# Two batches of a macaron block per core: batch 1's attention scores with the keys on the partitions, and two smaller shifts of work

## What was changed

Batch 1 is treated in two halves of 256 queries. "by_key" computes scores with 128 keys on the partitions and 256 queries in the free dimension, two key tiles to a PSUM bank. ScalarE copies them to SBUF ("key_scores"), VectorE takes maxima over the key tiles ("column_max"), TensorE turns that ("top"), VectorE reduces it to one maximum a query ("query_max"), and TensorE spreads it over all partitions ("level"). VectorE subtracts ("centre"), ScalarE makes the exponent and its high part, GpSimd the low part; these are the left operands of "weigh" as they stand. The four "prob" steps of batch 1 are gone. The sum of the probabilities comes from columns of ones behind the values (258 columns instead of 256 in two of three products). Norm 5 0 now stands behind weigh 1 3, and in VectorE's order statistics 5 1 stands behind norm_lo 5 0. The low part of chunk 17 goes from GpSimd to VectorE. Apart from this, ScalarE rounds both weights of chunk 0, and the first rotation waits for 2 of the 5 square sums, of which two stand later in ScalarE's order.

```diff
-    chunk 12, chunk 13, chunk 14, score 1 0, chunk 15, score 1 1, chunk 16, chunk 17, prob 1 0, score 1 2, weigh 1 0,
-    prob 1 1, score 1 3, weigh 1 1, prob 1 2, down 2 0, down 2 1, prob 1 3, weigh 1 2, norm 5 0, weigh 1 3, down 2 2,
+    chunk 12, chunk 13, chunk 14, by_key 1 0 0, by_key 1 0 1, chunk 15, top 1 0, by_key 1 1 0, level 1 0, by_key 1 1 1,
+    chunk 16, top 1 1, chunk 17, level 1 1, weigh 1 0, weigh 1 1, down 2 0, down 2 1, weigh 1 2, weigh 1 3, norm 5 0, down 2 2,
...
-    silu 9, silu 10, hidden_hi 8, norm_hi 2 0, norm_hi 2 1, weight_check 3, hidden_hi 9, silu 11, weight_check 4,
-    hidden_hi 10, hidden_hi 11, exp_table, rotated_hi 0 0, values_hi 0 0, values_hi 0 1, rotated_hi 0 1, exponent 0 0,
+    silu 9, silu 10, hidden_hi 8, norm_hi 2 0, norm_hi 2 1, hidden_hi 9, silu 11,
+    hidden_hi 10, hidden_hi 11, weight_check 3, weight_check 4, exp_table, rotated_hi 0 0, values_hi 0 0, values_hi 0 1, rotated_hi 0 1, exponent 0 0,
...
-    rotated_hi 1 1, values_hi 1 1, tanh 13, hidden_hi 12, hidden_hi 13, tanh 14, tanh 15, hidden_hi 14, tanh 16,
-    exponent 1 0, exponent 1 1, tanh 17, prob_hi 1 0, hidden_hi 15, prob_hi 1 1, hidden_hi 16, exponent 1 2,
-    hidden_hi 17, exponent 1 3, prob_hi 1 2, normalise 5 0, prob_hi 1 3, silu_table, norm_hi 5 0,
+    rotated_hi 1 1, values_hi 1 1, tanh 13, hidden_hi 12, tanh 14, hidden_hi 13, key_scores 0 0, hidden_hi 14,
+    key_scores 0 1, tanh 15, key_scores 1 0, hidden_hi 15, key_exponent 0 0, key_exponent 0 1, key_hi 0 0,
+    tanh 16, key_hi 0 1, key_scores 1 1, tanh 17, hidden_hi 16, key_exponent 1 0, key_hi 1 0, hidden_hi 17,
+    key_exponent 1 1, key_hi 1 1, silu_table, normalise 5 0, norm_hi 5 0,
...
-    statistics 0 0, normalise_early 0 0, statistics 0 1, first_gate_hi, norm_lo 0 0, normalise_early 0 1, norm_lo 0 1,
+    statistics 0 0, normalise_early 0 0, statistics 0 1, norm_lo 0 0, normalise_early 0 1, norm_lo 0 1,
...
-    values_lo 1 1, opening 14, hidden 14, opening 15, row_max 1 0, hidden 15, row_max 1 1, opening 16, opening 17,
-    hidden 16, prob_lo 1 0, hidden 17, attended 1 0, row_max 1 2, prob_lo 1 1, row_max 1 3, total, attended 1 1,
-    statistics 5 0, fed 2 0, prob_lo 1 2, fed 2 1, attended 1 2, prob_lo 1 3, norm_lo 5 0, attended 1 3,
+    values_lo 1 1, opening 14, hidden 14, column_max 0, opening 15, query_max 0, hidden 15, centre 0 0, centre 0 1,
+    column_max 1, query_max 1, opening 16, hidden 16, centre 1 0, opening 17, hidden 17, attended 1 0, centre 1 1, total,
+    hidden_lo 17, attended 1 1, statistics 5 0, fed 2 0, fed 2 1, attended 1 2, attended 1 3, norm_lo 5 0,
...
-    hidden_lo 16, hidden_lo 17, inverse_std 5 0, inverse_std 5 1, hidden_lo 20, hidden_lo 21, hidden_lo 23
+    key_lo 0 0, key_lo 0 1, hidden_lo 16, key_lo 1 0, key_lo 1 1, inverse_std 5 0, inverse_std 5 1, hidden_lo 20, hidden_lo 21, hidden_lo 23
...
+        scratch = gate_up_int[:].rearrange("p h w c k -> p (h w c k)").bitcast(F32)
+        centred_scores = [scratch[:, s * 1024:(s + 1) * 1024].rearrange("p (j c) -> p j c", j=HALF_BANKS) for s in range(2)]
+        pair_top = scratch[:, 2048:2560]
+        key_top = [scratch[:, 2560 + s * HALF_TOKENS:2560 + (s + 1) * HALF_TOKENS] for s in range(2)]
+        key_hi, key_lo = ([part[1][:, HALF_BANKS * s:HALF_BANKS * (s + 1)] for s in range(2)] for part in (hid_hi, hid_lo))
...
+                def key_lo_half(half, j):
+                    wait(key_hi_ready, HALF_BANKS * half + j + 1, KEY_HALVES)
+                    nc.gpsimd.tensor_tensor(key_lo[half][:, j], centred_scores[half][:, j], key_hi[half][:, j].bitcast(F32),
+                                            ALU.subtract).then_inc(key_lo_ready, 1)
...
-                sides = slice(UP if h == 0 else GATE, UP + 1)
-                nc.scalar.activation(gate_up_hi[:, h, sides], gate_up_low[:, h, sides], ACT.Copy).then_inc(gate_up_ready, 1)
+                nc.scalar.activation(gate_up_hi[:, h], gate_up_low[:, h], ACT.Copy).then_inc(gate_up_ready, 1)
...
+                    if run == 0 and (b, w) == (0, Q):
+                        act.wait_ge(squared, CHECKS)
...
+                def key_scores(half, j):
+                    wait(score_ready, TILES * BY_KEY + HALF_BANKS * half + j + 1, SCORES)
+                    if j == 1:
+                        wait(pair_top_ready, half + 1, 2)
+                    nc.scalar.activation(centred_scores[half][:, j], att_ps[j][:], ACT.Copy).then_inc(key_scores_ready, 1)
+                def key_exponent(half, j):
+                    wait(centred, HALF_BANKS * half + j + 1, KEY_HALVES)
+                    nc.scalar.activation(centred_scores[half][:, j], centred_scores[half][:, j], ACT.Exp,
+                                         scale=D ** -0.5).then_inc(key_exp_ready, 1)
+                def key_hi_half(half, j):
+                    wait(key_exp_ready, HALF_BANKS * half + j + 1, KEY_HALVES)
+                    nc.scalar.activation(key_hi[half][:, j], centred_scores[half][:, j], ACT.Copy).then_inc(key_hi_ready, 1)
...
-                            dve.wait_ge(squared, CHECKS)
+                            dve.wait_ge(squared, DOWN_CHECKS)
...
+                def column_max(half):
+                    wait(score_ready, TILES * BY_KEY + HALF_BANKS * (half + 1), SCORES)
+                    wait(key_scores_ready, HALF_BANKS * half + 1, KEY_HALVES)
+                    reuse(key_top_ready, half, 2)
+                    nc.vector.tensor_tensor(pair_top, centred_scores[half][:, 0], att_ps[1][:], ALU.max).then_inc(pair_top_ready, 1)
+                    wait(pair_top_ready, half + 1, 2)
+                    nc.vector.tensor_tensor(key_top[half], pair_top[:, 0:HALF_TOKENS], pair_top[:, HALF_TOKENS:], ALU.max).then_inc(key_top_ready, 1)
+                def query_max(half):
+                    wait(top_turned, half + 1, 2)
+                    nc.vector.tensor_reduce(query_top[:, HALF_TILES * half:HALF_TILES * (half + 1)],
+                                            turn_ps[:, 0:HALF_TOKENS].rearrange("p (u k) -> p u k", k=P), AX_X, ALU.max).then_inc(query_top_ready, 1)
+                def centre(half, j):
+                    wait(level_ready, half + 1, 2)
+                    wait(key_scores_ready, HALF_BANKS * half + j + 1, KEY_HALVES)
+                    scores = centred_scores[half][:, j].rearrange("p (k q) -> p k q", k=2)
+                    level = turn_ps[:, HALF_TOKENS:].unsqueeze(1).broadcast_to([P, 2, HALF_TOKENS])
+                    nc.vector.tensor_tensor(scores, scores, level, ALU.subtract).then_inc(centred, 1)
...
+                    if b == BY_KEY:
+                        nc.vector.reciprocal(prob_inv[:, t:t + 1], banks[BANK["weigh", b, t]][:, D:D + 1]).then_inc(inv_ready, 1)
...
-                    if run == 0 and (m, w) == (0, GATE):
-                        wait(first_gate_ready, 1, 1)
-                    elif run == 0 and m < CHUNKS:
+                    if run == 0 and m < CHUNKS:
...
+                def by_key(b, half, j):
+                    tokens = slice(half * HALF_TOKENS, (half + 1) * HALF_TOKENS)
+                    if half == 0:
+                        wait(v_lo_ready, 2 * b + j + 1, 2 * BATCHES)
+                    else:
+                        wait(key_scores_ready, j + 1, KEY_HALVES)
+                    for u in range(2):
+                        k = 2 * j + u
+                        scores = att_ps[j][:, u * HALF_TOKENS:(u + 1) * HALF_TOKENS]
+                        k_hi, k_lo = (part[:, K, :, k * P:(k + 1) * P] for part in (qk_hi, qk_lo))
+                        q_hi, q_lo = (part[:, Q, :, tokens] for part in (qk_hi, qk_lo))
+                        wait(qk_hi_ready, 2 * b + 2, 2 * BATCHES)
+                        products(scores, [(k_hi[:, c], q_hi[:, c]) for c in range(DC)], last=False)
+                        wait(q_lo_ready, b + 1, BATCHES)
+                        products(scores, [(k_hi[:, c], q_lo[:, c]) for c in range(DC)], first=False, last=False)
+                        wait(k_lo_ready, b + 1, BATCHES)
+                        last = products(scores, [(k_lo[:, c], q_hi[:, c]) for c in range(DC)], first=False)
+                    last.then_inc(score_ready, 1)
...
+                def top_turn(b, half):
+                    bank_free(("top", b, half))
+                    if half:
+                        wait(centred, HALF_BANKS, KEY_HALVES)
+                    wait(key_top_ready, half + 1, 2)
+                    for u in range(HALF_TILES):
+                        last = nc.tensor.transpose(turn_ps[:, u * P:(u + 1) * P], key_top[half][:, u * P:(u + 1) * P], ident[:])
+                    last.then_inc(top_turned, 1)
+                def level(b, half):
+                    wait(query_top_ready, half + 1, 2)
+                    for u in range(HALF_TILES):
+                        t = HALF_TILES * half + u
+                        last = nc.tensor.transpose(turn_ps[:, HALF_TOKENS + u * P:HALF_TOKENS + (u + 1) * P],
```

(79 more changed lines are left out.)

## What the kernel has to compute

```python
def ffn(x):                                   # weights: int32 in -127..127, scaled by 1/127
    return (silu(x @ w_gate.T) * (x @ w_up.T)) @ w_down.T
def attention(x):                             # one head of 256, 512 tokens a batch
    q, k = rope(x @ wq.T + bq), rope(x @ wk.T + bk)
    v = x @ wv.T + bv
    return softmax(q @ k.T / sqrt(256)) @ v
x = x + 0.5 * ffn(layernorm(x))               # x: (16, 512, 256) float32, hidden 768
x = x + attention(layernorm(x))
x = x + 0.5 * ffn(layernorm(x))
```

## Where the time went without the edit

| What | Value |
| --- | --- |
| Time, median of 3 runs | 128.66 us |
| The profiled execution: its own time, its span | 128.72 us, 126.9 us |
| TensorE matmul (PE) busy | 122.0 us, 96% of the span, 766 instructions |
| VectorE (DVE), ScalarE (ACT), GpSimd (POOL) busy | 86.8, 69.9, 62.2 us |
| PE's share of the chain that ended last | 87% (DVE 5%, DMA 5%) |
| Mean granted TensorE clock of the eight cores | 0.998 to 1.000 |
| One DVE product of 128x512 with PSUM (L676) | 685 ns |
| One ACT copy of 128x512 (L543; from PSUM, L524), one exponent (L564) | 632; 598; 688 ns |
| One POOL subtraction of 128x512 (L456) | 1298 ns |

### Profiler output for the unedited kernel

The page is one execution under the profiler, slowest core; times in us unless marked ns, Lnnn a source line. Parts: engine busy times, 40 slices in busy tenths (PEclk is TensorE's granted clock), DMA queues, the critical chain, the costliest instruction groups (busy, mean ns, idle before and its releaser), DMA issues.

```text
span 126.9 us, 2131 instructions; the slowest of 8 cores (126.3 to 126.9 us)
## 1 busy us (share of the span) xinstructions
PE 122.0 (96%) x766; PEld 110.3 (87%) x766; DVE 86.8 (68%) x224; ACT 69.9 (55%) x130; POOL 62.2 (49%) x67
## 2 busy tenths in 40 slices
PE   5979999999999999999999999999999999999991
PEld 5969888899887899889989898888899999988990
DVE  0586976157446957998899894989679586475431
ACT  4045997998689633227635355564737550386500
POOL 2220477897796598912004896379038202005420
DMA  3799999500000000000000000000000000040004
GB/s 114 213 225 313 278 153 274 212 4 0 0 0 3 5 0 0 0 0 5 0 0 0 0 3 0 5 0 0 0 0 0 5 0 0 0 165 5 0 10 165
DMA packets 3324, 6.84 MB, mean 54 GB/s; under 512 B 752, under 2 KB 1776, under 8 KB 3184
## 3 DMA queue, kind: packets, MB, share of 16 engines
q1 hardware_dynamic: 3312, 6.69, 18.3%
HBM read 5.64 MB, written 1.05 MB: 53 GB/s over the span
## 4 chain that ended last, share of the span: by engine, by line
PE 87%; DVE 5%; DMA 5%; SPq 0%; issue 0%
PE gate_ps L787 27%; PE up_ps L787 23%; PE att_ps L787 21%; PE out_ps L787 9%; DMA resid<-x 5%; PE att_ps L815 2%; PE turn_ps L958 2%; DVE qk_lo L712 2%; DVE bn L630 1%; PE turn_ps L787 1%; PE turn_ps L815 1%; DVE resid L687 1%; DVE v_lo L716 1%; PE up_ps L958 1%; PE up_ps L815 0%; PE gate_ps L815 0%
## 5 line engine op out<-in xcount | busy, mean ns | idle before, releaser
L456 POOL TENSOR_TENSOR hid_lo<-hid,hid_hi 128x512 fp32r<-128x512 f32 x21 | 27.1, 1298 | 23.6 <-ACT hid_hi L543 22.3
L443 POOL TENSOR_TENSOR rstd<-var_eps,minus_half 128x2 f32<-128x2 f32 x12 | 9.3, 776 | 30.9 <-DVE var_eps L636 30.9
L676 DVE TENSOR_TENSOR hid<-gated,up_ps 128x512 f32<-128x512 f32 x24 | 16.4, 685 | 10.9 <-ACT gated L535 8.5
L543 ACT ACTIVATE hid_hi<-hid 128x512 fp32r<-128x512 f32 x24 | 15.1, 632 | 4.9 <-DVE hid L676 4.9
L787 PE MATMUL gate_ps<-xt_hi,gate_up_hi 128*128 128x512 f32 (+1 forms) x56 | 16.0, 367 | 0.7 <-DVE gate_up_hi L759 0.7
L787 PE MATMUL gate_ps<-xt_lo,gate_up_hi 128*128 128x512 f32 (+1 forms) x56 | 15.7, 362 | 0.0
L787 PE MATMUL up_ps<-xt_lo,gate_up_hi 128*128 128x512 f32 (+1 forms) x56 | 15.5, 359 | 0.0
L787 PE MATMUL up_ps<-xt_hi,gate_up_hi 128*128 128x512 f32 (+1 forms) x56 | 15.5, 359 | 0.0
L535 ACT ACTIVATE gated<-gate_ps 128x512 f32<-128x512 f32 x18 | 10.6, 593 | 3.8 <-PE gate_ps L787 3.8
L787 PEld LDWEIGHTS gate_ps<-xt_lo,gate_up_hi 128*128 128x128 f32 x56 | 10.0, 188 | 1.7
L787 PEld LDWEIGHTS up_ps<-xt_hi,gate_up_hi 128*128 128x128 f32 x56 | 10.0, 188 | 1.6
(11 more groups left out here) (154 smaller groups left out, 339.3 us busy)
## 6 DMA issues: line engine op xcount, KB each, us to landing
gate_up_int<-gate_up SPq DMA_DIRECT2D x1, 1536.0 KB, 11.2
resid<-x SPq DMA_DIRECT2D x4, 256.0 KB, 5.7
gate_up_int<-gate_up_halves SPq DMA_DIRECT2D x6, 128.0 KB, 5.6
turned_qk<-down SPq DMA_DIRECT2D x1, 768.0 KB, 8.6
cross<-qkv SPq DMA_DIRECT2D x2, 256.0 KB, 9.3
rope_sb<-rope SPq DMA_DIRECT2D x1, 512.0 KB, 7.9
out<-resid SPq DMA_DIRECT2D x1, 512.0 KB, 2.7
out<-resid SPq DMA_DIRECT2D x1, 384.0 KB, 2.5
```

The lines of the kernel that those rows point to most:

```text
L443: nc.gpsimd.tensor_tensor(rstd[:, half], var_eps[:, half], minus_half[:], ALU.pow).then_inc(rstd_ready, 1)
L456: nc.gpsimd.tensor_tensor(hid_tile(hid_lo, m), hid[:, m % 3], hid_tile(hid_hi, m).bitcast(F32), ALU.subtract).then_inc(hid_lo_ready, 1)
L543: nc.scalar.activation(hid_tile(hid_hi, m), hid[:, m % 3], ACT.Copy).then_inc(hid_hi_ready, 1)
L676: nc.vector.tensor_tensor(hid[:, m % 3], gated[:, m % 2], up_ps[m % 2][:], ALU.mult).then_inc(hid_ready, 1)
```

## A guess before measuring

The prediction took TensorE, busy 96% of the span, to bound the kernel where the change acts. Its terms, -0.64 + 0.1 + 0.5 + 0.4 = +0.36 us, gave 129.0 us, range 128.1 to 129.9.

## On the chip

The kernel needs nearly the same time, 0.28% more.

The kernel takes 128.92 us (median of 22 runs, 128.66 to 129.47) against 128.62 us before on the same chips: a ratio of 1.0028 with a 95% interval of 1.0015 to 1.0041, so 0.3 us slower, clear of noise but less than half a per cent. A few executions were much slower than the rest of the same kernel (one of the 22 before took 143.10 us); the medians hold them, the ratios leave them out. The profiled execution took 129.21 us with a span of 127.4 us.

What follows compares the result with a forecast made beforehand.

Steps and rivals of the forecast that it cites:

- TensorE saves 0.64 us: Batch 1's attention on TensorE: four probability turns go (-1.76), eight small transposes come (+0.88), scores cost +0.24; net -0.64 us.
- The last norm waits 0.5 us: In the last norm, statistics 5 1 behind norm_lo 5 0 make about 4.3 us against TensorE's 3.8 of work: +0.5 us.
- Chunk 17's low part is late by 0.4 us: VectorE's queue up to hidden_lo 17 ends 0.3 to 0.5 us after down 2 0 wants it: +0.4 us.
- The earlier rotation gains nothing: At the first rotation, the key's low part waits behind down 1 1 and the statistics, so rotating earlier gains nothing.
- Chunk 0's weights on ScalarE cost 0.1 us: ScalarE's first rounding doubles in width, making xt_hi and the low part 0.2 us later; TensorE already waits there: +0.1 us.
- The way to slower that the prediction named: Batch 1's maximum-to-split queue on VectorE and ScalarE holds weigh another 0.6 us: 129.7 us; slower by over 0.5%: 0.30.

## Looking back

### Why the prediction was right in its sum and wrong in two of its steps

The prediction was 129.0 us, +0.36 us, and the kernel after took 128.92 against 128.62 us. The sum came out, but partly by luck: a gain of the earlier rotation that was put at nothing (about 0.35 us) cancelled a saving of TensorE that was put too high and waits that were put too low. It also called the change not measurable; over 22 runs it was (ratio 1.0028, 1.0015 to 1.0041).

The main cause of the loss is shown: batch 1's new form takes work off TensorE, but makes TensorE wait for VectorE at two places, inside the product down 2 0 and ahead of the last norm's second half. With only the earlier rotation put into the kernel before, it ran at a ratio of 0.9969; with the whole change at 1.0028. So the rest of the change costs 0.6%, about 0.75 us, and, on the eight cores of the profiled executions, 0.73 us from the start of chunk 0 to the end of TensorE's work. TensorE's way, the time from the start of one of its steps to that of another, is 0.69 us longer from batch 1's first score to the chunks behind the last norm: about 1.15 are waits, and about -0.45 is TensorE's net saving.

**TensorE saves 0.64 us: too large, it was about 0.45.** Four turns of 0.44 us went (-1.76) and eight transposes of 0.11 came (+0.88), as forecast. The scores cost 5.80 us against 5.50 (+0.30, forecast +0.24), and a chunk behind a small transpose is a little longer (0.93 or 0.94 us for its first four matmuls instead of 0.91). The net is what is left of the 0.69 us without the waits, 0.50 in down 2 0 and 0.64 in the last norm.

**The last norm waits 0.5 us: right in mechanism, slightly small.** The forecast was that the statistics of the second half start late, since VectorE now takes the low part of the first half's tiles ahead of them. They started 0.98 us behind the end of the tile that they need, instead of 0.04. In a kernel that took them early, from the wrong tiles but with all the work, TensorE's way from the last norm's first half to the second half's chunks fell from 6.32 to 5.68 us: the wait is worth 0.64.

**Chunk 17's low part is late by 0.4 us: right in mechanism.** VectorE starts this step at 97.75 us, though its input is there at 96.88, and TensorE's gap in down 2 0 was 0.43 us. With the slower restart behind the gap, this product and the next took 3.37 us, where two such products without a gap take 2.88. So the wait is worth 0.50. With the step moved one place up in VectorE's order, ahead of the two small steps of the total of the squares, the gap fell to 0.16 and TensorE's way by 0.27 us; the kernel took 128.64 us. The forecast had counted only VectorE's queue, and in this order that was right: the step ran unblocked, in 0.68 us. Two places up it was not: there it overlapped GpSimd's subtraction by 0.70 us and took 1.25 us, and the kernel took 129.13 us.

**The earlier rotation gains nothing: wrong, and it hid the other misses.** The prediction said that VectorE's low part of batch 0's keys waits behind a down step and its statistics, so that an earlier rotation could not help. It did start there, but it could not run from there. It took 2.19 us, against 1.22 when nothing stood beside it, because it waited for GpSimd's low part of the queries, which ended 1.1 us behind VectorE's start. The earlier rotation lets GpSimd end about 0.6 us sooner against VectorE's order; the key part then takes 1.61 us, and TensorE's gap of 0.27 us there, with 0.13 more behind it, is gone. Measured alone, the earlier rotation gave 128.08 us, a ratio of 0.9969, and shortened TensorE's way by 0.34 to 0.37 us. With a GpSimd step of 1.02 us put ahead of the queries' part in the kernel after, the key part was stretched to 2.56 us and the kernel took 129.70 us. The rows that showed it were there before: one step with two lengths (2.19 and 1.22 us) in one kernel, and the longer one in the chain of waits, right ahead of TensorE.

The Trainium skill, page "SBUF — State Buffer", section "Who interferes with whom", says that a VectorE instruction with two inputs in SBUF contends with a GpSimd instruction that reads SBUF, and that the one that comes second is blocked until the first is done. The traces agree: in all eight kernels, on every core, VectorE's low part of batch 0's keys ended 1.07 to 1.10 us behind the end of GpSimd's step, whether they overlapped by 0.5, 1.1 or 1.5 us.

**Chunk 0's weights on ScalarE cost 0.1 us: not resolved.** In one core of each kernel where the weights came late, chunk 0 began 1.10 us behind the start of ScalarE's rounding before (8.39 against 7.29) and 1.26 after (8.27 against 7.01). Where the weights came early there was no difference: about 0.15 us behind the x tiles' high part in both. The arrival of x moves the start by more than this, and no run undid this part alone.

**The way to slower that the prediction named did not come.** It was that the long queue of maximum, level, centre, exponent and split would hold the weigh steps of batch 1 by another 0.6 us. TensorE's list has no wait ahead of weigh 1 0 and weigh 1 1. (Its price of 129.7 us is 0.1 too high: 129.0 and 0.6 are 129.6.)

### What to carry to other kernels

A step that takes two lengths in one trace is a term to price: before it is said that an earlier input gains nothing, look at what the other engine of the pair does while it runs. When TensorE is 96% busy, work taken off it pays only where the engines that take over still finish ahead of it; here about 0.45 us saved brought about 1.15 us of waits. Moving one late step earlier must be read together with what it meets there and what it pushes back: VectorE's late step one place earlier gained 0.27 us, two places earlier lost 0.32.

### What the runs showed of the hardware that was not expected

A VectorE subtraction with both inputs in SBUF does not share with a GpSimd subtraction that was there first; it stands until GpSimd is done: from 0.5 to 1.5 us of overlap, each further 0.1 us of it adds 0.1 us. 128x1024 took 1.22 us free, and 1.61, 2.19 and 2.56 us with the start 0.5, 1.1 and 1.5 us ahead of GpSimd's end, and 128x512 took 0.68 us free, and 0.83 and 1.25 with 0.3 and 0.7 us of overlap. The ends lie 1.08 and about 0.54 us behind GpSimd's, a little less than the free lengths. GpSimd's small inverse root, issued behind a waiting VectorE step, took 1.68 to 1.71 us instead of 0.70, so the turn goes to the one that was waiting.
